# Transposing loads for the expert batches, and counting products behind the probability transposes

## What was changed

In the expert stage a batch is loaded by two transfers: one that transposes the 768 bytes of values of each row straight into the layout of the up product, and one for the number and the weights (36 bytes a row). TensorE's transposes, the PSUM buffer that they wrote, and ScalarE's copy are taken out; the transposed batch has 4 buffers in place of 2, and the up product 4 PSUM buffers in place of 3. A load waits for the up product of the batch that had its buffer, in place of the transposes. The rows of a batch lie on the partitions in another order (r p in place of p r).

In the tower stage, TensorE's counting products (with their waits) move behind the transposes of block t-1, of the attention output and of the probabilities, and VectorE's second routing part moves behind the first normalisation.

The diff, with the removal of the lines that moved cut short:

```diff
@@ -58,6 +58,7 @@
+UPS = 4
@@ -647,8 +648,6 @@
                                       ALU.add).then_inc(s["h1_set"], 1)
                     dve.wait_ge(s["h1_set"], f + 1)
                     statistics(h1[f % H_RING], st1, mv1, "1", f + 1)
-                if due:
-                    route_steps(grp, 2)
                 if runs(t, 0):
                     normalise(h1[f % H_RING], mv1, rs1, xn1, "1", f + 1)
                 if t == 0:
@@ -662,6 +661,7 @@
                     dve.scalar_tensor_tensor(out=bp[32:33, :], in0=bp32[32:33, :], scalar=WS, in1=bp[32:33, :],
                                              op0=ALU.mult, op1=ALU.subtract).then_inc(s["setup2"], 1)
                 if due:
+                    route_steps(grp, 2)
                     route_steps(grp, 3)
                 e, piece = expert_piece(t)
                 if e is not None:
@@ -787,6 +787,24 @@
                     embed(0)
                     embed(1).then_inc(s["embedded"], 1)
                 grp, counted = groups(t, 8)
+                if runs(t, 1):
+
+                    pe.wait_ge(s["lo1"], g + 1)
+                    need(pe, s["v_set"], g)
+                    turn(xs1, token_bank[:].bitcast(F16), lambda n, c: (3 * n + c) * ROWS).then_inc(s["turned1"], 1)
+                if runs(t, 5):
+
+                    pe.wait_ge(s["o_lo_set"], d + 1)
+                    need(pe, s["h2_set"], d)
+                    turn(os_, far[:].bitcast(F16), lambda n, c: (2 * c + n) * 128).then_inc(s["o_turned"], 1)
+                if runs(t, 4):
+
+                    pe.wait_ge(s["exp_set"], c + 1)
+                    for n in range(2):
+                        for m in range(QUADS):
+                            ins = pe.transpose(scores[0:VKEYS, n, 128 * m:128 * m + 128],
+                                               prob[:, n, TRIO * m:TRIO * m + TRIO, :].rearrange("p h c -> p (h c)"), identf[:])
+                        ins.then_inc(s["prob_turned"], 1)
                 if counted:
 
                     pe.wait_ge(s["marks_set"], grp + 1)
@@ -798,24 +816,6 @@
                             ins = pe.matmul(counts[:, n, :], (above16 if i == n else ones16)[0:rows, 0:ROWS], marks[0:rows, i, :],
                                             start=(i == 0), stop=(i == min(n, tiles - 1)))
                     ins.then_inc(s["counted"], 1)
-                if runs(t, 1):
...
@@ -925,23 +925,23 @@
         def sem(name):
             return ctx.enter_context(nc.semaphore(name))
 
-        rows = [sb(f"rows{k}", [128, PARTS, PAYLOAD], U16) for k in range(4)]
+        rows = [sb(f"rows{k}", [128, PARTS, PAYLOAD - NUMBER_AT], U16) for k in range(4)]
         token = [sb(f"token{k}", [128, PARTS], U32) for k in range(4)]
         weight = [sb(f"weight{k}", [128, PARTS], F32) for k in range(4)]
         b2s = sb("b2s", [128, EXPERTS, D], F32)
         bias2 = [sb(f"bias2_{k}", [128, D], F32) for k in range(4)]
         bias = [sb(f"bias{k}", [128, MF], F32) for k in range(2)]
-        xT = [sb(f"e_xT{k}", [128, PARTS, 3, 128], F16) for k in range(2)]
+        xT = [sb(f"e_xT{k}", [128, 3, BATCH], F16) for k in range(4)]
         act_out = sb("act_out", [128, MF, BATCH], F32)
         g_hi = [sb(f"g_hi{k}", [128, MF, BATCH], F16) for k in range(2)]
         g_lo = [sb(f"g_lo{k}", [128, MF, BATCH], F16) for k in range(2)]
         y = [sb(f"y{k}", [128, PARTS, D], F32) for k in range(2)]
         carrier = sb("e_carrier", [32, 2], F32)
-        up = [pb(f"up{k}", [128, BATCH], F32) for k in range(3)]
+        up = [pb(f"up{k}", [128, BATCH], F32) for k in range(UPS)]
         down = pb("down", [128, PARTS, 512], F32)
-        turned = pb("turned", [128, 2, 512], F32)
-        s = {n: sem("e_" + n) for n in "turned xT_set up_done gelu_done hi_done lo_done down_done y_set biased meta_set memory carried b2_in".split()}
+        s = {n: sem("e_" + n) for n in "up_done gelu_done hi_done lo_done down_done y_set biased meta_set memory carried b2_in".split()}
         s_rows = [sem(f"e_rows{k}") for k in range(4)]
+        s_xT = [sem(f"e_xT_in{k}") for k in range(4)]
         s_sent = [sem(f"e_sent{k}") for k in range(2)]
         SENT = 16 * PARTS
         block = ctx.enter_context(nc.Block())
@@ -961,7 +961,8 @@
             def load(u, k):
                 at = batch_row[0:1, u:u + 1] if isinstance(u, int) else batch_row[0:1, bass.ds(u, 1)]
                 row = sp.value_load(at, min_val=0, max_val=SPARE)
-                sp.dma_start(rows[k][:], sorted_dram[bass.ds(row, BATCH), :].rearrange("(p r) c -> p r c", r=PARTS))\
+                sp.dma_start(xT[k][:], sorted_dram[bass.ds(row, BATCH), 0:NUMBER_AT].bitcast(F16), transpose=True).then_inc(s_xT[k], 16)
+                sp.dma_start(rows[k][:], sorted_dram[bass.ds(row, BATCH), NUMBER_AT:PAYLOAD].rearrange("(r p) c -> p r c", r=PARTS))\
                   .then_inc(s_rows[k], 16)
 
             load(0, 0)
@@ -971,7 +972,7 @@
             def body(u, k, p):
                 if not last(u, 1):
 
-                    need(sp, s["turned"], u - 1)
+                    need(sp, s["up_done"], MF * (u - 1))
                     need(sp, s["meta_set"], u - 1)
                     load(u + 2, (k + 2) % 4)
 
@@ -998,28 +999,17 @@
 
         @block.scalar
         def _(act):
-            def take(u, k):
-
-                act.wait_ge(s["turned"], u + 1)
-                need(act, s["up_done"], MF * (u - 1))
-                act.copy(xT[k % 2][:].rearrange("p n c r -> p (n c r)"), turned[:].rearrange("p b n -> p (b n)").bitcast(F16)[:, 0:3 * BATCH])\
-                   .then_inc(s["xT_set"], 1)
-
             def gelu(u, k):
                 act.wait_ge(s["meta_set"], u + 1)
                 for m in range(MF):
                     act.wait_ge(s["up_done"], MF * u + m + 1)
                     need(act, s["lo_done"], MF // 2 * (u - 1) + m // 2 + 1)
-                    act.activation(act_out[:, m, :], up[m % 3][:], ACT.Gelu, bias=bias[k % 2][:, m:m + 1], scale=1.0 / WS)\
+                    act.activation(act_out[:, m, :], up[(MF * k + m) % UPS][:], ACT.Gelu, bias=bias[k % 2][:, m:m + 1], scale=1.0 / WS)\
                        .then_inc(s["gelu_done"], 1)
 
-            take(0, 0)
-            take(1, 1)
             gelu(0, 0)
 
             def body(u, k, p):
-                if not last(u, 1):
-                    take(u + 2, k + 2)
                 if not last(u):
                     gelu(u + 1, k + 1)
 
@@ -1034,9 +1024,9 @@
                 need(dve, s["gelu_done"], MF * (u - 1))
                 dve.tensor_scalar(bias[k % 2][:], b1s[:, bass.ds(e, 1), :].rearrange("p a m -> p (a m)"), 0.0, None, ALU.add)
                 dve.tensor_scalar(bias2[k][:], b2s[:, bass.ds(e, 1), :].rearrange("p a d -> p (a d)"), WS, None, ALU.mult)
-                dve.tensor_scalar(weight[k][:], rows[k][:, :, WEIGHT_AT:PAYLOAD].bitcast(F32)[:, :, bass.ds(e, 1)].rearrange("p n a -> p (n a)"),
+                dve.tensor_scalar(weight[k][:], rows[k][:, :, WEIGHT_AT - NUMBER_AT:].bitcast(F32)[:, :, bass.ds(e, 1)].rearrange("p n a -> p (n a)"),
                                   0.0, None, ALU.add)
-                dve.tensor_copy(token[k][:], rows[k][:, :, NUMBER_AT:WEIGHT_AT].bitcast(U32).rearrange("p n a -> p (n a)"))\
+                dve.tensor_copy(token[k][:], rows[k][:, :, 0:WEIGHT_AT - NUMBER_AT].bitcast(U32).rearrange("p n a -> p (n a)"))\
                    .then_inc(s["meta_set"], 1)
 
             def split(u, k):
@@ -1071,22 +1061,13 @@
 
         @block.tensor
         def _(pe):
-            def turn(u, k, p):
-                rows_in(pe, k, p)
-                need(pe, s["xT_set"], u)
-                for n in range(PARTS):
-                    for c in range(3):
-                        bank, at = (3 * n + c) // 8, (3 * n + c) % 8 * 128
-                        ins = pe.transpose(turned[:, bank, :].bitcast(F16)[:, at:at + 128], rows[k][:, n, 128 * c:128 * c + 128].bitcast(F16), ident16[:])
-                ins.then_inc(s["turned"], 1)
-
-            def up_product(u, k, e):
-                pe.wait_ge(s["xT_set"], u + 1)
+            def up_product(u, k, p, e):
+                pe.wait_ge(s_xT[k], 16 * (p + 1))
                 for m in range(MF):
-                    need(pe, s["gelu_done"], MF * u + m - 2)
+                    need(pe, s["gelu_done"], MF * u + m - UPS + 1)
                     for j, (c, w, h) in enumerate(PRODUCTS):
-                        ins = pe.matmul(up[m % 3][:], w1s[h][:, bass.ds(e, 1), w, 128 * m:128 * m + 128].rearrange("p a c -> p (a c)"),
-                                        xT[k % 2][:, :, c, :], start=(j == 0), stop=(j == len(PRODUCTS) - 1))
+                        ins = pe.matmul(up[(MF * k + m) % UPS][:], w1s[h][:, bass.ds(e, 1), w, 128 * m:128 * m + 128].rearrange("p a c -> p (a c)"),
+                                        xT[k][:, c, :], start=(j == 0), stop=(j == len(PRODUCTS) - 1))
                     ins.then_inc(s["up_done"], 1)
 
             def down_product(u, k, e):
```

(18 more changed lines are left out.)

## What the kernel has to compute

```python
h = tokens + pos_embed
h = h + local_attn(layernorm(h))          # softmax over keys within 6 tokens
flat = layernorm(h)                        # (12608, 192)
probs = softmax(flat @ router_w.T)         # (12608, 8)
top_w, top_i = top_k(probs, 2); top_w = top_w / top_w.sum(-1)
out = 0
for e in range(8):
    w_e = sum(top_w * (top_i == e), -1)
    hid = gelu(flat @ w1[e] + b1[e])       # 192 -> 768
    out = out + w_e * (hid @ w2[e] + b2[e])
h = h + out
```

## The kernel as it stood

| what | us |
|---|---|
| median of 3 runs | 1631.99 |
| lowest and highest | 1623.08, 1639.81 |
| the profiled execution's own time | 1638.75 |
| its span in the profile | 1637.0 |
| TensorE matmuls busy | 1471.8 |
| TensorE weight loads busy | 1222.1 |
| VectorE busy | 1114.5 |
| GpSimd busy | 856.6 |
| ScalarE busy | 721.7 |

### Profiler output for the unedited kernel

One profiled execution on the slowest core, in us unless ns is written; L12 is line 12 of the kernel. 1 busy time (PEld: TensorE's weight loads), 2 busy tenths in 40 slices (PEclk: granted clock), 3 DMA queues, 4 the chain that ended last, 5 costly groups with the idle time before them and its releaser, 6 DMA issues. The chain is left out here.

```text
span 1637.0 us, 52314 instructions
## 1 busy us (share of the span) xinstructions
PE 1471.8 (90%) x18345; PEld 1222.1 (75%) x18346; DVE 1114.5 (68%) x2883; ACT 721.7 (44%) x1209; POOL 856.6 (52%) x900
## 2 busy tenths in 40 slices
PE   5999999998989999998643999999999999999995
PEld 4787888877878887887532777777777777777774
DVE  2577878777877787776554666666666666666663
ACT  2455554454545544454222444444444444444441
POOL 4235665555655665565441555555555555555554
PEclk9999999999999999999656999999999999999998
DMA  5665656556565657554314344444344444444432
GB/s 168 176 180 157 195 142 189 158 158 190 148 189 145 198 141 200 153 149 114 91 43 142 59 60 59 61 61 64 59 59 59 61 59 61 59 61 61 65 36 30
DMA packets 190165, 182.64 MB, mean 112 GB/s; under 512 B 86362, under 2 KB 166438, under 8 KB 188990
## 3 DMA queue, kind: packets, MB, share of 16 engines
q1 hardware_dynamic: 125834, 111.46, 25.1%
q0 software_dynamic: 41680, 41.84, 17.4%
q10 hardware_dynamic: 22499, 27.28, 5.3%
HBM read 104.93 MB, written 65.29 MB: 104 GB/s over the span
## 5 line engine op out<-in xcount | busy, mean ns | idle before, releaser
L992 POOL DMA_INDIRECT out<-y,token x219 | 368.6, 1683 | 73.6 <-issue 72.8
L1100 PE MATMUL down<-w_hi,g_hi 128*128 x1314 | 323.6, 246 | 2.1 <-DVE y L1066 1.1
L1102 PE MATMUL down<-w_hi,g_lo 128*128 x1314 | 323.0, 246 | 0.0
L1101 PE MATMUL down<-w_lo,g_hi 128*128 x1314 | 322.9, 246 | 0.0
L1088 PE MATMUL up<-e_xT,w_hi 128*128 128x384 f16 x1314 | 286.7, 327 | 0.0
L1013 ACT ACTIVATE act_out<-up,bias 128x384 f32<-128x384 f32 x438 | 251.2, 582 | 73.1 <-PE up L1088 73.0
L390 POOL DMA_INDIRECT sorted_scratch<-payload,place x212 | 220.1, 1038 | 59.7 <-issue 56.7
L779 PE MATMUL near<-we,patches 128*120 128x192 f32 x1272 | 223.9, 333 | 18.6 <-DMA patches<-in_xt 10.9
L1005 ACT COPY e_xT<-turned 128x1152 f16<-128x1152 f16 x73 | 81.7, 1119 | 353.0 <-PE turned L1080 353.0
L779 PEld LDWEIGHTS near<-we,patches 128*120 128x120 f32 x1272 | 208.1, 185 | 28.9 <-issue 28.1
L1049 DVE TENSOR_TENSOR g_lo<-act_out,g_hi 128x768 f16<-128x768 f32 x219 | 210.0, 959 | 7.6
(11 more groups left out here) (155 smaller groups left out, 2680.9 us busy)
## 6 DMA issues: line engine op xcount, KB each, us to landing
patches<-in_xt SPq DMA_DIRECT2D x53, 720.0 KB
rows<-sorted_scratch SPq DMA_DIRECT2D x73, 301.5 KB, 2.8
v_diag<-v_scratch SPq DMA_DIRECT2D x159, 89.2 KB
v_scratch<-v_rows SPq DMA_DIRECT2D x53, 191.2 KB, 3.3
tab<-tab_scratch SPq DMA_DIRECT2D x53, 180.0 KB
out<-h ACTq DMA_DIRECT2D x52, 180.0 KB
stage<-in_w ACTq DMA_DIRECT2D x8, 1152.0 KB
k_diag<-qk SPq DMA_DIRECT2D x424, 15.8 KB
```

What stands on the lines that cost most here:

```text
L992: pool.indirect_dma_start(out=out, out_offset=bass.IndirectOffsetOnAxis(ap=token[k][:, n:n + 1], axis=0), in_=y[k % 2][:, n, :], in_offset ...
L1100: pe.matmul(dst, g_hi[k % 2][:, m, cols], high, start=(m == 0), stop=False)
L1101: pe.matmul(dst, g_hi[k % 2][:, m, cols], low, start=False, stop=False)
L1102: ins = pe.matmul(dst, g_lo[k % 2][:, m, cols], high, start=False, stop=(m == MF - 1))
```

## Expected

The prediction took TensorE to bound the expert stage; 1632 us less 36 us for the transposes and 16 us for the tower's counting products gave 1580 us, range 1555 to 1625 us.

## Measured

Run time went down by 3.5%.

The changed kernel takes 1574.25 us (median of 4 runs, 1571.64 to 1581.96); the kernel before, run beside it on the same chip, 1632.6 us (4 runs). The ratio is 0.9654, with a 95% interval of 0.9592 to 0.9716: 58 us less. The profiled execution has a span of 1580.2 us against 1637.0 us.

A forecast was written before the change was run, and what follows sets the result against it.

The forecast's parts named there:

- TensorE bounds the expert stage: Expert stage: every TensorE microsecond taken away shortens the end; 45% of the span, 737 us, is on its products.
- 10.1 us a batch: Expert stage: time on TensorE's products for each of 73 batches, from the 737 us of the chain of waits.
- a load 9.6 us: Expert stage: the transposing load stays hidden at anything under about 9.6 us a batch.
- nine tenths busy in every slice of the page's right half: Expert stage: TensorE is busy in nine tenths or more of every slice, at full clock.
- The transposes, 0.50 us a batch, 36 us: Expert stage: nine transposes hold TensorE for 0.50 us in each of 73 batches; 36 us go.
- Nothing for ScalarE's copy: Expert stage: the copy behind the transposes goes, but ScalarE wasn't the limit, so nothing is counted.
- Nothing for the fourth up buffer: Expert stage: no gain is counted for the fourth up buffer.
- The transposing load stays hidden: Expert stage: loads run batches ahead in four buffers, so only their rate matters; under about 9.6 us a batch is hidden.
- The rival, a load that takes 12 us of every batch: Expert stage: the load's rate becomes the limit, adding 139 us, to about 1771 us; slower by over 1% had chance 0.21.
- some more packets: Expert stage: the transposing load was expected to add some more packets; no number given.
- No new wait: Expert stage: the transposing load was expected to bring no new wait.
- The tower, 16 us: Tower stage: idle time before the counting products, 32 us over 27 groups, goes; half counted, 16 us.

## Looking back

### Why the prediction was right, and where a step of it was off

The measured outcome, 1632.6 to 1574.25 us, has one main cause: in the expert stage TensorE is the limit, and the nine transposes of each of 73 batches were taken off it. With the transposes alone put back as work that nobody reads, the kernel came back from 0.9654 to 0.9826 of the time before, 28 us. With 3 PSUM buffers for the up product put back as well, it came to 0.9887, another 10 us, and a batch (the time from the first to the last result of the stage, divided by 72) took the 9.93 us of before again. The rest, 16 to 18 us, is the tower's new order. The forecast was 1580 us, by 36 us from the transposes and 16 us from the tower.

- **TensorE bounds the expert stage: right.** The chain of waits after the change is still up and down products, and a batch fell from 9.93 to 9.37 us. The forecast read 10.1 us a batch out of the chain's share of the span, and so allowed a load 9.6 us, where 9.4 us would have been right; nothing hung on it. That TensorE is nine tenths busy in every slice of the page's right half doesn't hold for its first two, with 4 and 3 tenths, nor for its last, with 5; the first two lie at the change from the tower to this stage, the last at the end of it.
- **The transposes, 0.50 us a batch, 36 us: right in kind, too large in size.** Between first and last result they are worth 0.41 us a batch (9.37 to 9.785 us with them put back) or 0.46 us (9.47 to 9.93 us with 3 up buffers), 30 to 33 us over the 72 steps. A likely reason is that they had covered part of a gap at the start of the down product: with them put back, the idle time of its weight loads in 600 us is 6.7 us, and without them 13.3 us.
- **Nothing for ScalarE's copy: right.** With the transposes and 3 up buffers put back and the copy still away, a batch took 9.929 us, as before.
- **Nothing for the fourth up buffer: wrong.** This is the step that failed. With 3 buffers put back alone a batch took 9.471 us in place of 9.374 us, 7 us over the stage; with the transposes there, the difference is 0.144 us, 10 us. In the stage's steady run the up product never stood still for a buffer, and so the profile's busy time gave no hint; the gap stood at the down product, in the idle time of its weight load, of which 20.6 us in 600 us of the kernel before had no other releaser than the instruction stream. The transposes fell 3 to 6 us short of their 36 us and the buffer brought 7 to 10 us that the forecast had put at nothing; that the stage's sum came out so near, 40.0 us, is luck.
- **The transposing load stays hidden: right.** It landed in 4.1 us, and with every batch loaded three times a batch still took 9.364 us. The rival, a load that takes 12 us of every batch, fell. The "some more packets" were eleven times as many, 1584 a batch on SyncE's queue against 144, at no cost to TensorE. The Trainium skill, page "VectorE: DVE Perf Modes", section "The three transpose paths", gives 1309 ns for 128x128 by DMA; nine of them in a row would be 11.8 us, an estimate. The trace disagrees with that estimate for one transfer of 384x384, which landed in 4.1 us. The Trainium skill, page "Advanced Engine Details and Errata", section "X-Bar Transpose (TRN2)", says that such transfers are as fast as regular ones. Here they weren't quite: 4.1 us to landing against 2.8 us, though the plain load also carried the 36 bytes of number and weights a row.
- **No new wait: one small one came.** The first gelu of the stage waits for the expert biases, which are now loaded behind two transposing loads in place of two plain ones, and TensorE stood 2.7 us for it, once.
- **The tower, 16 us: right in kind, and the closeness is partly luck.** It ended 16.5 us earlier, and with the tower of before put back the kernel took 0.0095 of the time more, 16 us, a difference of two ratios that are each known to 0.003 or 0.006. Idle time ahead of the counting products fell by 21.2 us in 560 us, and 13.2 us came up again ahead of the probability transposes, so that 8.0 us stayed, in place of the half, 11 us. Up to the tower's last embedding product TensorE stood idle 77.1 us before and 64.1 us after: 13.0 us of the 16.5 us. The other 3.5 us are its busy time for the same instructions, 678.3 against 674.8 us, which goes with the clock: from 60 us on, the granted clock fell three times from 2.4 to 1.2 GHz in the profile before, each time right behind a wait of 1.8 us ahead of the counting products (at 224.8, 521.1 and 668.8 us), and in the profile after not once. Four more profiles with the new order show one to three such falls each, behind waits of 1.3 to 2.3 us ahead of the probability transposes, 61.6 to 67.8 us of idle time and the last embedding product at 742.3 to 749.4 us, against 738.9 us; with the old order it stood at 755.4 and 758.6 us. From pair to pair of profiles the gain is thus 6 to 20 us, and that 16 us came out so exactly is luck. VectorE's move had no part in it that can be seen: undone alone, the ratio was 0.9641.

### What to carry to other kernels

When one engine bounds a stage, price what leaves it by its own duration there, and then look at the idle time of its weight loads and at its "issue" gaps as well: a busy matmul row can hide that the instruction stream is late. A buffer more can pay without the engine ever standing still for one: here a fourth one was worth 7 to 10 us, and, as the order of the instructions has it, by letting a register load behind the buffer's wait start earlier. Here a slower transfer was free because its rate, not its latency, had to fit into a step; loading every batch three times showed how much room was left.
